# Token experts of a vision tower in full 128-column blocks, with the skip projection and x-hat moved earlier in the step

## The chip, the cores and the metric

The program runs on the 8 cores of one Trainium2 chip. The batch of 64 images is split evenly: each core computes 8 images on its own, and no core talks to another. The time is that of the slowest core, in microseconds (us) on the device. Engines are named as the profile names them: PE (TensorE matmuls), PEld (its weight loads), DVE (VectorE), ACT (ScalarE), POOL (GpSimd) and SP (SyncE, which issues most DMAs).

## The reference, cut to what matters

The tower has a patch embedding, a test-time-training (TTT) attention, a layer of four token experts with top-1 routing, a causal attention and a layer of soft experts. The change touches the experts, the TTT layer's output projection, and the order in which the three are computed. All is fp32, with D = 192 and 196 tokens an image.

```
h = patches @ W.T                                          # token embedding
xn = layernorm(h)
q, k, v = xn @ qkv_weight.T + bias                         # 12 heads of 16
Z1 = k @ W1 + b1                                           # per head
x_hat = (Z1 - mean) / sqrt(var + 1e-6); grad = f(x_hat, v - k, gamma, beta, eta)
W1n, b1n = W1 - k.T @ grad, b1 - sum(grad)                 # one step on the whole image
Z1_bar = layernorm(q @ W1n + b1n) * gamma + beta
h = h + (q + Z1_bar) @ proj_weight.T + proj_bias
x = layernorm(h)
idx = argmax(x @ router_w + router_b)                      # over 4 experts
hid = gelu(x @ w1[e] + b1[e]); y = hid @ w2[e] + b2[e]     # for all e
h = h + x + sum over e of (idx == e) * y[e]
...                                                        # causal attention, then soft experts
```

## The kernel before, in words

**Tiling.** An image's 196 tokens are 2 tiles of 98 (`TT`, `TP`); its 192 features are 2 chunks of 96 (`DC`, `DP`). Token-major tensors have 98 partitions, feature-major ones 96, or 97 where a row of ones carries a bias. An fp32 matmul of the program stands in the trace as two instructions on PE (each with its weight load on PEld), a transpose as one.

**Stages.** The first part of the program (`token_stages`) is a pipeline over images: in step s, image f = s is embedded, normalised and projected, image m = s - 1 goes through the TTT update and its output projection, and image n = s - 2 through the token experts. After step 7 a straight stretch finishes image 7's TTT, the experts of image 6 (`before`) and 7 (`last`), interleaved with the causal attention of image 0. Then come the attention of the other images (`att.body`) and the soft experts (`experts`), which the change leaves alone. Steps 1 to 4 also hold small pieces of preparation for the attention (`PIECES`, `attention.prepare` on DVE).

**Order.** Each engine's order is written out by hand in a `body(f, m, n)`, one for PE, ACT, DVE and POOL, called for each step. Engines run their own lists in order and wait on semaphores (`wait_ge`), so an instruction that waits holds back all that stands behind it on its engine. `Steps` counts the steps of DVE's own dependent chains.

**Experts of image n.** `m_turn_x` (4 transposes) makes the normalised image feature-major in bank YB, ACT's `m_xnT_out` copies it, `router` (L516) makes the four logits, and `hidden(n, e)` (L527) makes expert e's hidden layer as 2 output chunks of 96 columns by 2 input chunks: 4 matmuls of 196 columns. `gelu` (L696) is one ACT instruction an expert. `output(n, e)` (L541) is 2 token tiles by 2 hidden chunks: 4 matmuls of 192 columns into YB; DVE's `add_expert` (L908) adds it into `acc`, weighted by `chosen`, which DVE's `choose` (L887 to L897) makes from the logits. There is one output bank, so `output(n, e)` waits for the `add_expert` of e - 1. The biases of both layers ride in row 97 of the weights.

**TTT of image m.** DVE's `x_hat` (L802) opens the step; POOL's `gamma2_xh`, DVE's `less_target`, POOL's `g_xh` and DVE's `grad_in` follow; PE's `gradient` (L472) goes into bank GB, DVE's `new_w1` (L835 to L842) makes the new weights, PE's `zbar` (L482) uses them, ACT squares it, DVE's `zbar_variance` sums it, POOL's `zbar_root` (L332) takes the power -1/2, DVE's `normalise_zbar` (L853) scales, PE's `turn_zb` transposes, ACT's `zbT_out` (L686) copies, and `project_out` (L495, L496 for the skip part from the input, L501 for the rest) fills GB once more, which `add_residual` (L859) adds to h.

**Image f.** `embed` (L424), `turn_x` (L91), `project_z` (L440, 384 columns), `project_kl` (L440, 204 columns, bank KL), and POOL's `z_root` for the scale of the x-hat of the next step.

## Time and profile before

| what | value |
|---|---|
| time, median of 3 runs | 764.68 us (763.45 to 766.02) |
| the profiled execution | 763.0 us |
| its span, slowest core (core 0) | 760.8 us |
| spans of the 8 cores | 751.9 to 760.8 us |
| PE busy | 690.4 us, 91% of the span |
| DVE, ACT, POOL busy | 60%, 41%, 23% |
| chain that ended last, by engine | PE 64%, DVE 19%, DMA 5%, POOL 4%, ACT 4% |
| mean granted TensorE clock, by core | 0.942 to 0.958 |

The span is the time from a core's first to its last instruction; the 2.2 us between the span and the execution's own time lie outside it. Busy shares are means over stages with different limits, so each step is read by itself: the timeline lists an engine's instructions in order of time, merged where equal ones follow each other, with the idle time ahead of them and what ended it; the windows give each engine's busy time in a stretch, with PE's granted clock as a share of 2.4 GHz in the column behind the busy times (then DMA share and GB/s; 1.00 is the upper of its two levels, 0.50 would be the lower, 1.2 GHz). On PE the reported length of a matmul includes the end of its pipeline, so the pace of a run of matmuls is read from their starts.

### The profile page before, as it was taken

Reading aid. Unit: us, or ns where it says so; the run is one execution under the profiler, and the core shown is the slowest. Engines: PE = TensorE matmul, PEld = TensorE weight load, DVE = VectorE, ACT = ScalarE, POOL = GpSimd, SP = SyncE. Lnnn points to the kernel's source line nnn. Section 1 sums busy time; section 2 is a strip of 40 time slices with the busy share of each in tenths; the row PEclk is TensorE's granted clock in tenths of the full one; section 3 lists DMA queues with packets and bytes.
Section 4 is the critical chain, followed back from the end, with each engine's and each line's share of the span. In section 5 each row is a group of like instructions: output and inputs, shape, how many; then the busy total and the mean of one; then the engine's idle time right before and its main releaser. Section 6 shows DMA issues by size and latency. Waiting matters only on the chain.

```text
span 760.8 us, 13595 instructions; the slowest of 8 cores (751.9 to 760.8 us)
## 1 busy us (share of the span) xinstructions
PE 690.4 (91%) x5160; PEld 603.7 (79%) x5160; DVE 454.1 (60%) x1416; ACT 311.9 (41%) x854; POOL 172.9 (23%) x174
## 2 busy tenths in 40 slices
PE   4587999999988989999999999987889989999995
PEld 3456887888887767888878788776879989999995
DVE  5347567665776455888888888768553323423326
ACT  1132333343331633666666666575433323132211
POOL 2342653554342000111111111011100111001112
PEclk9867998999999877999999999999779999999999
DMA  8300000000000045000101010110675999999422
GB/s 196 69 1 11 12 1 12 12 1 1 0 2 0 1 144 179 2 32 12 43 1 44 1 43 2 43 42 1 183 233 142 273 277 310 299 291 300 102 63 64
DMA packets 44858, 65.50 MB, mean 86 GB/s; under 512 B 2641, under 2 KB 35191, under 8 KB 44504
## 3 DMA queue, kind: packets, MB, share of 16 engines
q1 hardware_dynamic: 35210, 58.19, 26.7%
q10 hardware_dynamic: 9584, 6.45, 4.2%
q8 instruction: 41, 0.67, 0.4%
q14 instruction: 23, 0.19, 0.1%
HBM read 50.84 MB, written 7.50 MB: 77 GB/s over the span
## 4 chain that ended last, share of the span: by engine, by line
PE 64%; DVE 19%; DMA 5%; POOL 4%; ACT 4%; issue 3%; SPq 0%; POOLq 0%; DVEq 0%; ACTq 0%
PE psum L2278 7%; PE psum L2247 5%; PE psum L2287 5%; PE psum L1553 5%; PE psum L440 5%; PE psum L1409 4%; PE psum L527 4%; PE psum L1599 4%; DMA expw_x<-slots 3%; PE psum L541 3%; PE psum L2253 3%; PE psum L1479 2%; PE psum L1466 2%; ACT ad_weights L1699 2%; PE psum L91 2%
## 5 line engine op out<-in xcount | busy, mean ns | idle before, releaser
L2356 ACT ACTIVATE exp_hid<-psum,expw_vectors 128x128 f32<-128x128 f32 x192 | 51.4, 399 | 111.2 <-PE psum L2253 111.2
L1699 ACT ACTIVATE ad_weights<-psum,ad_npk 98x98 f32<-98x98 f32 x192 | 56.2, 397 | 30.0 <-DVE ad_npk L1845 29.9
L1355 POOL TENSOR_TENSOR ad_s_rstd<-ad_s_veps,ad_mhalf 128x2 f32<-128x2 f32 x32 | 22.6, 707 | 178.9 <-DVE ad_s_veps L1939 178.9
L2211 POOL TENSOR_TENSOR exp_y_tile<-exp_y_tile,exp_b 128x768 f32<-128x768 f32 x14 | 23.2, 1680 | 153.7 <-DMA exp_y_tile<-exp_y 153.7
L527 PE MATMUL psum<-tm_m_xnT,tm_moe 97*96 97x196 f32 (+1 forms) x256 | 54.2, 365 | 0.0
L2396 DVE COPY exp_y<-psum 128x384 f32<-128x384 f32 x32 | 17.9, 558 | 60.6 <-PE psum L2278 60.6
L1553 PE MATMUL psum<-ad_d_xnT,ad_phi 96*128 96x196 f32 x256 | 52.5, 352 | 0.6 <-ACT ad_d_xnT L1726 0.6
L1599 PE MATMUL psum<-ad_d_xn,ad_d_weights 98*128 98x193 f32 x256 | 49.5, 336 | 1.6 <-ACT ad_slot_in L1746 1.6
L541 PE MATMUL psum<-tm_moe,tm_hidT 97*98 97x192 f32 (+1 forms) x256 | 47.5, 327 | 1.1 <-DVE tm_logits L882 1.1
L527 PEld LDWEIGHTS psum<-tm_m_xnT,tm_moe 97*96 97x96 f32 (+1 forms) x256 | 45.3, 182 | 2.7 <-issue 0.3
L332 POOL TENSOR_TENSOR tm_zrstd<-tm_zvar,tm_mhalf 98x24 f32<-98x24 f32 x8 | 33.3, 4162 | 60.3 <-DVE tm_zvar L777 60.3
L2287 PE MATMUL psum<-exp_y_tile,mix_weights 128*98 128x193 f32 x256 | 46.3, 330 | 0.7 <-DVE exp_acc L2413 0.7
L1599 PEld LDWEIGHTS psum<-ad_d_xn,ad_d_weights 98*128 98x128 f32 x256 | 42.2, 192 | 5.7 <-issue 4.4
L1553 PEld LDWEIGHTS psum<-ad_d_xnT,ad_phi 96*128 96x128 f32 x256 | 44.7, 201 | 2.1 <-ACT ad_d_xnT L1726 0.8
L2278 PE MATMUL psum<-expw_w,exp_hid 128*128 128x192 f32 x264 | 46.1, 328 | 0.0
L541 PEld LDWEIGHTS psum<-tm_moe,tm_hidT 97*98 97x98 f32 (+1 forms) x256 | 41.6, 166 | 4.7 <-issue 4.5
L440 PE MATMUL psum<-tm_w_in,tm_xnT 96*98 96x384 f32 (+3 forms) x128 | 43.1, 492 | 2.1 <-DVEq L976 2.1
L2278 PEld LDWEIGHTS psum<-expw_w,exp_hid 128*128 128x128 f32 x264 | 43.2, 190 | 0.5
L2287 PEld LDWEIGHTS psum<-exp_y_tile,mix_weights 128*98 128x98 f32 x256 | 41.0, 165 | 2.3 <-issue 1.0
L1842 DVE TENSOR_REDUCE ad_peak<-psum 98x9 f32<-98x882 f32 x32 | 34.4, 1074 | 8.3 <-PE psum L1470 8.3
L1409 PE MATMUL psum<-ad_w_in,ad_xnT 96*98 96x192 f32 (+3 forms) x128 | 38.1, 432 | 0.0
L1746 ACT ACTIVATE ad_slot_in<-psum,ad_s_shift,ad_s_rstd 128x192 f32<-128x192 f32 x64 | 29.7, 526 | 19.9 <-POOL ad_s_shift L1369 19.9
(247 smaller groups left out, 1482.4 us busy)
## 6 DMA issues: line engine op xcount, KB each, us to landing
expw_w<-in_soft_w SPq DMA_DIRECT2D x23, 1152.0 KB, 14.8
exp_w<-in_soft_w SPq DMA_DIRECT2D x9, 1152.0 KB, 13.1
expw_x<-slots SPq DMA_DIRECT2D x16, 384.0 KB, 12.9
exp_y_tile<-exp_y ACTq DMA_DIRECT2D x64, 96.0 KB, 7.9
slots<-ad_slot_in SPq DMA_DIRECT2D x7, 768.0 KB, 3.2
tm_xp<-in_patches SPq DMA_DIRECT2D x8, 196.0 KB, 2.6
out<-exp_acc SPq DMA_DIRECT2D x8, 147.0 KB
tm_moe<-in_moe SPq DMA_DIRECT2D x1, 1155.0 KB
```

The lines of the kernel that those rows point to most:

```text
L440: mm = nc.tensor.matmul(o, xnT[f.b][0:K, c, t * TP:(t + 1) * TP], w_in[0:K, c, lo:hi], start=c == 0, stop=c == 1)
L527: mm = nc.tensor.matmul(HB[e % 2][0:DP, o * TOKENS:(o + 1) * TOKENS], w_1[0:K, c, e, o * DP:(o + 1) * DP], m_xnT[0:K, c], start=c == 0, st ...
L541: mm = nc.tensor.matmul(YB[0:TP, t * D:(t + 1) * D], hidT[e][0:K, c, t * TP:(t + 1) * TP], w_2[0:K, c, e], start=c == 0, stop=c == 1)
L1409: mm = nc.tensor.matmul(o, xnT[0:K, c, t * TP:(t + 1) * TP], w_in[0:K, c, lo:hi], start=c == 0, stop=c == 1)
L1553: mm = nc.tensor.matmul(ps[0:128, cols_bank(n, q), s * TOKENS:(s + 1) * TOKENS], phi[:, c, (2 * q + s) * 128:(2 * q + s + 1) * 128], d_xnT ...
L1599: mm = nc.tensor.matmul(ps[0:128, sums_bank(n, q), s * (D + 1):(s + 1) * (D + 1)], d_weights[q % 2][:, t, s * 128:(s + 1) * 128], d_xn[n % ...
L1699: ins = nc.scalar.activation(weights[:, j, columns], ps[0:TP, j, columns], ACT.Exp, bias=npk[:, h, t:t + 1])
L1842: nc.vector.tensor_reduce(peak[:, group, 2:2 + CAUSAL // TP], ps[0:TP, 0:GH, 0:CAUSAL].rearrange("p h (b k) -> p h b k", k=TP), AX_X, ALU. ...
L2247: nc.tensor.matmul(out_at(m, e), w_1[k % W1_BUFS][:, e, m * 128:(m + 1) * 128], xT_a[k % 2][:, e], start=m == 0, stop=False, skip_group_ch ...
L2278: mm = nc.tensor.matmul(ps[0:ROWS, bank, parity * D:(parity + 1) * D], hid[k % 2][:, m, e], w_2[k % W2_BUFS][:, e, m], start=m == 0, stop= ...
L2287: mm = nc.tensor.matmul(ps[0:TP, bank, t * (D + 1):(t + 1) * (D + 1)], mix_weights[:, n, tile, tokens], y_tile[tile % Y_BUFS][:, n], start ...
L2356: ins = nc.scalar.activation(hid[k % 2][:, m, e], ps[0:128, HIDS[e], m * ROWS:(m + 1) * ROWS], ACT.Gelu, bias=b_1[:, k * GE + e, m:m + 1])
```

## The change

**Experts.** The four hidden layers of 192 columns are laid out as 6 blocks of 128 columns: blocks 0, 2, 3 and 5 are the first 128 columns of an expert (`WHOLE`), blocks 1 and 4 hold the last 64 columns of two experts each. Inputs are split 128 + 64 instead of 96 + 96. `hidden_blocks` multiplies the 128 input rows into one block; `hidden_pairs` does the 64 remaining input rows of two blocks from the upper and the lower half of the partitions, with `m_xnT` holding these 64 rows twice (so `m_turn_x` has six transposes). `outputs(n, pair)` makes two experts at once into two banks: 128 hidden rows each, then the two halves of the shared block. Hidden biases go to `gelu`'s bias operand, router bias to DVE's read of the logits, and output biases become a matmul of the transposed choice (`turn_chosen`, `chosenT_out`, `bias`, `add_bias`), ahead of the outputs. `gelu` is six ACT instructions instead of four.

**Skip projection.** The part of the output projection that reads the input (`skip_out`) stands behind `gradient` and goes into the bank of the key projection, KL (for image 7 into GB), where the rest follows. So `project_kl` moves to the end of the step and waits until DVE has read the sum (`h_added`).

**x-hat.** `x_hat(f)` moves from the head of the next step to the end of its own step, ahead of the last two `add_expert`. On DVE `new_w1` also moves ahead of `normalise` and the attention pieces, `read_logits` and `choose` behind them, and `zbar_variance` ahead of `residuals`; on ACT `zbar_squares` moves ahead of `xnT_out`, the squares of z are split from `z_out`.

```diff
+KA = 128
+KB = D - KA
+BLOCKS = EXPERTS * D // 128
+WHOLE = (0, 2, 3, 5)
...
+    def out_bank(m):
+
+        return GB if m.n == IMAGES - 1 else KL
...
+            if f.n is not FIRST:
+                pe.wait_ge(h_added, f.n)
...
-        def project_out(m):
+        def skip_out(m):
 
...
+                o, ts = out_bank(m)[0:TP, t * D:(t + 1) * D], slice(t * TP, (t + 1) * TP)
...
+
+        def project_out(m):
+
             pe.wait_ge(zbT_done, m.n + 1)
...
+            for t in range(TT):
+                a_at, b_at = (slice(c * TOKENS + t * TP, c * TOKENS + (t + 1) * TP) for c in range(2))
+                nc.tensor.transpose(YB[:, a_at], m_xn[:, t, 0:KA], ident[0:TP, 0:TP])
+                nc.tensor.transpose(YB[:, b_at], m_xn[:, t, D - 2 * KB:D], ident[0:TP, 0:TP])
+                mm = nc.tensor.transpose(YB[0:KB, b_at], m_xn[:, t, KA:D], ident[0:TP, 0:TP])
+            mm.then_inc(m_xnT_psum, 1)
...
+            return HB[b % 2][:, b // 2 % 2 * TOKENS:(b // 2 % 2 + 1) * TOKENS]
...
+        def hidden_pairs(pairs):
+
+            for i in pairs:
+                for half in range(2):
+                    rows = slice(half * KB, (half + 1) * KB)
+                    nc.tensor.matmul(block_out(2 * i + half), w_1b[rows, i], m_xnT[rows, 1],
+                                     start=i % 2 == 0, stop=False, skip_group_check=True)
+
+        def hidden_blocks(blocks):
+
+            for b in blocks:
+                mm = nc.tensor.matmul(block_out(b), w_1a[:, b], m_xnT[:, 0], start=False, stop=True, skip_group_check=True)
+            mm.then_inc(hid_psum, 1)
+
+        def hidden(n):
+
+            pe.wait_ge(m_xnT_done, 2 * n.n + 1)
+            if n.n is not FIRST:
+                pe.wait_ge(y_used, n.n * Y_USES)
+            hidden_pairs((0, 1))
+            hidden_blocks((0, 2))
+            hidden_blocks((1, 3))
...
+            pe.wait_ge(gelu_done, n.n * BLOCKS + 4)
+            hidden_pairs((2,))
+            hidden_blocks((4,))
+            hidden_blocks((5,))
...
+        def turn_chosen(n):
+
+            pe.wait_ge(moe_steps, n.n * MOE_STEPS + CHOSEN_STEPS)
+            pe.wait_ge(logits_read, n.n + 1)
+            for t in range(TT):
+                mm = nc.tensor.transpose(YB[0:EXPERTS, t * TP:(t + 1) * TP], chosen[:, t], ident[0:TP, 0:TP])
+            mm.then_inc(logits_psum, 1)
...
+        def bias(n):
+
+            pe.wait_ge(m_xnT_done, 2 * n.n + 2)
+            pe.wait_ge(gelu_done, n.n * BLOCKS + 5)
+            for t in range(TT):
+                mm = nc.tensor.matmul(HB[0][0:TP, t * D:(t + 1) * D], chosenT[:, t * TP:(t + 1) * TP], moe_part["b_2"][0:EXPERTS],
+                                      start=t == 0, stop=True, skip_group_check=True)
+            mm.then_inc(y_psum, 1)
...
+            shared = (1, 4)[pair]
+            places = ((YB, WHOLE[2 * pair]), (HB[1 - pair], WHOLE[2 * pair + 1]))
+            for out, b in places:
+                for t in range(TT):
+                    nc.tensor.matmul(out[0:TP, t * D:(t + 1) * D], hidT[:, b, t * TP:(t + 1) * TP], w_2[:, b],
+                                     start=t == 0, stop=False, skip_group_check=True)
...
+                for half, (out, b) in enumerate(places):
+                    rows = slice(half * KB, (half + 1) * KB)
+                    mm = nc.tensor.matmul(out[0:TP, t * D:(t + 1) * D], hidT[rows, shared, t * TP:(t + 1) * TP], w_2[rows, shared],
+                                          start=False, stop=True, skip_group_check=True)
             mm.then_inc(y_psum, 1)
...
-            if n is not None and n.n == FIRST: pe.wait_ge(moe_in, 32)
+            if n is not None and n.n == FIRST: pe.wait_ge(moe_in, 16)
+            if n is not None: hidden(n)
             if n is not None: router(n)
-            if n is not None: hidden(n, 0)
-            if n is not None: hidden(n, 1)
             if m is not None: gradient(m)
-            if n is not None: output(n, 0)
+            if m is not None: skip_out(m)
+            if m is not None: zbar(m)
             if f is not None and f.n is not FIRST: turn_x(f)
-            if n is not None: hidden(n, 2)
-            if m is not None: zbar(m)
+            if n is not None: last_hidden(n)
+            if n is not None: turn_chosen(n)
             if f is not None: project_z(f)
-            if n is not None: output(n, 1)
-            if n is not None: hidden(n, 3)
-            if n is not None: output(n, 2)
-            if f is not None: project_kl(f)
+            if n is not None: bias(n)
+            if n is not None: outputs(n, 0)
             if m is not None: turn_zb(m)
             if m is not None: project_out(m)
-            if n is not None: output(n, 3)
+            if n is not None: outputs(n, 1)
+            if f is not None: project_kl(f)
...
+            if n is not None: m_xnT_out(n)
             if m is not None: q_out(m)
-            if n is not None: m_xnT_out(n)
             if f is not None and f.n is not FIRST: h_out(f)
-            if n is not None: gelu(n, 0)
-            if n is not None: gelu(n, 1)
+            if n is not None and n.n == FIRST: act.wait_ge(moe_in, 16)
+            if n is not None: gelu(n, 1, (0, 2))
+            if n is not None: gelu(n, 2, (1, 3))
+            if m is not None: zbar_squares(m)
             if f is not None and f.n is not FIRST: xnT_out(f)
-            if n is not None: gelu(n, 2)
-            if m is not None: zbar_squares(m)
+            if n is not None: gelu(n, 3, (4,))
+            if n is not None: gelu(n, 4, (5,))
+            if n is not None: chosenT_out(n)
+            if f is not None: z_squares(f)
+            if m is not None: zbT_out(m)
             if f is not None: z_out(f)
-            if n is not None: gelu(n, 3)
-            if m is not None: zbT_out(m)
             if f is not None: kl_out(f)
...
+        def add_bias(n, own):
+
+            dve.wait_ge(y_psum, n.n * 3 + 1)
+            own.settle()
+            flat = acc[:].rearrange("p t d -> p (t d)")
+            nc.vector.tensor_tensor(flat, flat, HB[0][0:TP, 0:TT * D], ALU.add).then_inc(y_used, 1)
+
+        def add_expert(n, e):
+
+            if e % 2 == 0:
+                dve.wait_ge(y_psum, n.n * 3 + e // 2 + 2)
+            dve.wait_ge(y_used, n.n * Y_USES + e + 1)
+            source = (YB, HB[1], YB, HB[0])[e]
...
-            if m is not None: x_hat(m)
             if n is not None: m_normalise(n)
+            if m is not None: less_target(m)
             if m is not None: coefficient(m, late)
-            if m is not None: less_target(m)
             if m is not None: grad_in(m, late)
             if f is not None and f.n is not FIRST: layernorm(f, early)
-            if n is not None: read_logits(n)
+            if m is not None: new_w1(m, late)
             if f is not None and f.n is not FIRST: normalise(f)
             for piece in PIECES.get(step, ()):
                 attention.prepare(dve, piece)
-            if m is not None: new_w1(m, late)
+            if n is not None: read_logits(n)
             if n is not None: choose(n, moe)
+            if m is not None: zbar_variance(m, late)
             if n is not None: residuals(n, moe)
-            if n is not None: add_expert(n, 0, moe)
-            if m is not None: zbar_variance(m, late)
             if f is not None: z_variance(f, early)
-            if n is not None: add_expert(n, 1, moe)
             if m is not None: normalise_zbar(m)
-            if n is not None: add_expert(n, 2, moe)
+            if n is not None: add_bias(n, moe)
+            if n is not None: add_expert(n, 0)
+            if n is not None: add_expert(n, 1)
             if m is not None: add_residual(m)
             if m is not None: m_layernorm(m, moe_own[m.n])
-            if n is not None: add_expert(n, 3, moe)
+            if f is not None: x_hat(f)
+            if n is not None: add_expert(n, 2)
+            if n is not None: add_expert(n, 3)
```

The host's packing of the weights (`moe_weights`) and the straight stretch for images 6 and 7 follow the same lines. The expert weights come by one DMA of 128 partitions instead of one of 96 and one of a single row.

PE's list in a step, from `zbar` (L482 before, L500 after) on; L91 is a transpose by the helper, `tm_hidT` the hidden layers, `tm_xnT` and `tm_w_in` the projections of image f. Before:

```order
L482 MATMUL psum<-tm_w_1n,tm_qT 98x96 x4
L440 MATMUL psum<-tm_w_in,tm_xnT 98x384 x4
L541 MATMUL psum<-tm_moe,tm_hidT 98x192 x4
L527 MATMUL psum<-tm_m_xnT,tm_moe 96x196 x4
L541 MATMUL psum<-tm_moe,tm_hidT 98x192 x4
L440 MATMUL psum<-tm_w_in,tm_xnT 98x204 x4
L91 MATMUL psum<-ident,tm_zb 96x98 x4
L495 MATMUL psum<-tm_w_qp,tm_xnT 98x192
```

After:

```order
L500 MATMUL psum<-tm_w_1n,tm_qT 98x96 x4
L91 MATMUL psum<-ident,tm_xn 96x98 x4
L545 MATMUL psum<-tm_m_xnT,tm_moe 128x196 x2
L551 MATMUL psum<-tm_m_xnT,tm_moe 128x196 x2
L586 MATMUL psum<-ident,tm_chosen 4x98 x2
L456 MATMUL psum<-tm_w_in,tm_xnT 98x384 x4
L594 MATMUL psum<-tm_moe,tm_chosenT 98x192 x2
L608 MATMUL psum<-tm_moe,tm_hidT 98x192 x4
L613 MATMUL psum<-tm_moe,tm_hidT 98x192 x4
L91 MATMUL psum<-ident,tm_zb 96x98 x4
L522 MATMUL psum<-tm_w_pg,tm_zbT 98x192 x4
```

The transposes of the choice (L586) now stand ahead of `project_z`, and between the transposes of `zb` and the matmuls that read their copy (L522) nothing is left.

DVE's list in step 2, around `new_w1` (L835 to L842 before, L918 to L925 after) and the attention piece (L1292, L1295 before; L1384, L1387 after). Before:

```order
L76 TENSOR_SCALAR tm_veps<-tm_mv 98x2
L882 COPY tm_logits<-psum 98x8
L82 TENSOR_SCALAR tm_xn<-h,tm_mv,tm_rstd 98x192 x2
L1292 TENSOR_REDUCE ad_phi_sum<-ad_slot_in 96x8 x3
L1292 TENSOR_REDUCE ad_phi_sum<-ad_d_weights 96x8
L1295 TENSOR_SCALAR ad_phi_sum<-ad_phi_sum 96x32
L835 TENSOR_REDUCE tm_gsum<-psum 97x12
L837 SCALAR_TENSOR_TENSOR tm_gc<-tm_gsum,psum 97x192
L840 TENSOR_TENSOR tm_gc<-tm_gc,tm_ttt_weights 97x192
L842 TENSOR_TENSOR tm_w_1n<-tm_ttt_weights,tm_gc 97x192
L887 TENSOR_REDUCE tm_top<-tm_logits 98x2
```

After:

```order
L76 TENSOR_SCALAR tm_veps<-tm_mv 98x2
L918 TENSOR_REDUCE tm_gsum<-psum 97x12
L920 SCALAR_TENSOR_TENSOR tm_gc<-tm_gsum,psum 97x192
L923 TENSOR_TENSOR tm_gc<-tm_gc,tm_ttt_weights 97x192
L925 TENSOR_TENSOR tm_w_1n<-tm_ttt_weights,tm_gc 97x192
L82 TENSOR_SCALAR tm_xn<-h,tm_mv,tm_rstd 98x192 x2
L1384 TENSOR_REDUCE ad_phi_sum<-ad_slot_in 96x8 x3
L1384 TENSOR_REDUCE ad_phi_sum<-ad_d_weights 96x8
L1387 TENSOR_SCALAR ad_phi_sum<-ad_phi_sum 96x32
L965 TENSOR_TENSOR tm_logits<-psum,tm_moe 98x8
L971 TENSOR_REDUCE tm_top<-tm_logits 98x2
```

The new weights now stand ahead of the piece, the choice still behind it, and with it the reading of the logits.

DVE's list at the end of a step, from `normalise_zbar` (L853 before, L936 after) to the normalising of the experts' input for the next step (L82). Before:

```order
L853 TENSOR_TENSOR tm_zb<-psum,tm_zrstd 98x384
L908 SCALAR_TENSOR_TENSOR tm_acc<-psum,tm_chosen,tm_acc 98x192 x2
L859 TENSOR_TENSOR h<-h,psum 98x384
L865 MEMSET tm_m_veps 98x2
L69 BN_STATS tm_m_stats<-h 98x6 x2
L71 MEMSET tm_m_veps 98x2
L73 BN_AGGR tm_m_mv<-tm_m_stats 98x2 x2
L76 TENSOR_SCALAR tm_m_veps<-tm_m_mv 98x2
L908 SCALAR_TENSOR_TENSOR h<-psum,tm_chosen,tm_acc 98x192 x2
L802 TENSOR_TENSOR tm_xh<-tm_zt,tm_grstd 98x192 x2
L82 TENSOR_SCALAR tm_m_xn<-h,tm_m_mv,tm_m_rstd 98x192 x2
```

After:

```order
L936 TENSOR_TENSOR tm_zb<-psum,tm_zrstd 98x384
L988 TENSOR_TENSOR tm_acc<-tm_acc,psum 98x384
L998 SCALAR_TENSOR_TENSOR tm_acc<-psum,tm_chosen,tm_acc 98x192 x4
L942 TENSOR_TENSOR h<-h,psum 98x384
L948 MEMSET tm_m_veps 98x2
L69 BN_STATS tm_m_stats<-h 98x6 x2
L71 MEMSET tm_m_veps 98x2
L73 BN_AGGR tm_m_mv<-tm_m_stats 98x2 x2
L76 TENSOR_SCALAR tm_m_veps<-tm_m_mv 98x2
L885 TENSOR_TENSOR tm_xh<-tm_zt,tm_grstd 98x192 x2
L998 SCALAR_TENSOR_TENSOR tm_acc<-psum,tm_chosen,tm_acc 98x192 x2
L998 SCALAR_TENSOR_TENSOR h<-psum,tm_chosen,tm_acc 98x192 x2
```

x-hat (L885) now stands two `add_expert` earlier, and three `add_expert` more stand between `zb` and the next image's experts.

## Rows read from the trace of the kernel before

**Rows 1.** The page: each engine's busy time, share of the span and count.

```profile
PE 690.4 (91%) x5160; PEld 603.7 (79%) x5160; DVE 454.1 (60%) x1416; ACT 311.9 (41%) x854; POOL 172.9 (23%) x174
```

**Rows 2.** Windows: steps 1 to 4, 6, then image 6; stretch, length, busy times, clock.

```profile
27.34:54.61 27.27, 16.95 (x73) 12.70 (x72) 10.79 (x38) 6.26 (x18) 14.25 (x7) 0.69 0.03 8
54.61:87.48 32.87, 28.45 (x151) 23.97 (x149) 20.50 (x63) 10.04 (x21) 15.48 (x9) 0.84 0.03 7
87.48:113.14 25.66, 23.93 (x149) 20.91 (x148) 17.14 (x58) 9.36 (x19) 13.08 (x8) 1.00 0.03 9
113.14:141.46 28.32, 26.56 (x151) 23.78 (x150) 17.60 (x58) 9.36 (x19) 13.43 (x8) 0.88 0.03 8
166.20:190.94 24.74, 23.70 (x151) 21.01 (x149) 16.02 (x57) 9.36 (x19) 11.91 (x7) 1.00 0.00 1
215.67:247.00 31.33, 26.55 (x183) 23.10 (x182) 22.64 (x75) 6.92 (x13) 8.51 (x7) 1.00 0.00 1
```

**Rows 3.** PE's timeline in step 6: start, length, line, operands, count, idle before.

```profile
168.89 0.54 PE L91 MATMUL psum<-ident,tm_m_xn 98*96 98x98 f32 x4 [0.55 <-DVE tm_m_xn L82]
...
170.72 2.89 PE L527 MATMUL psum<-tm_m_xnT,tm_moe 97*96 97x196 f32 x16
173.85 0.93 PE L472 MATMUL psum<-tm_g,tm_k 98*97 98x96 f32 x8 [0.24 <-DVE tm_g L829]
175.03 1.52 PE L541 MATMUL psum<-tm_moe,tm_hidT 97*98 97x192 f32 x8 [0.26 <-DVE tm_logits L882]
...
186.69 0.50 PE L91 MATMUL psum<-ident,tm_zb 98*96 98x98 f32 x4
...
189.63 1.47 PE L541 MATMUL psum<-tm_moe,tm_hidT 97*98 97x192 f32 x8
190.94 1.50 PE L462 MATMUL psum<-tm_xnT,tm_ttt_weights 97*96 97x196 f32 x8
```

**Rows 4.** PE's timeline in the soft experts: 128-row and 64-row matmuls.

```profile
710.56 2.84 PE L2247 MATMUL psum<-exp_xT_a,expw_w 128*128 128x128 f32 x24
713.33 1.61 PE L2253 MATMUL psum<-exp_xT_b,expw_w 64*128 64x128 f32 x24
714.87 1.55 PE L2287 MATMUL psum<-exp_y_tile,mix_weights 128*98 128x193 f32 x8
```

**Rows 5.** Source L2253: shortest, median and longest of its 64-row matmuls, ns.

```profile
L2253 PE MATMUL psum<-exp_xT_b,expw_w x288: 272/272/373, 563.6 to 714.7; 64*128 64x128 f32 x144
```

**Rows 6.** DVE's timeline in step 6: new weights, choice, variance.

```profile
176.22 0.35 DVE L835 TENSOR_REDUCE tm_gsum<-psum 97x12 f32<-97x192 f32 x1
...
177.66 0.15 DVE L887 TENSOR_REDUCE tm_top<-tm_logits 98x2 f32<-98x8 f32 x1
...
179.11 0.55 DVE L876 TENSOR_TENSOR tm_acc<-h,tm_m_xn 98x384 f32<-98x384 f32 x1
```

**Rows 7.** ACT's and POOL's timelines in step 6: copy of zb, root of its variance.

```profile
187.22 0.48 ACT L686 COPY tm_zbT<-psum 96x392 f32<-96x392 f32 x1 [2.54 <-PE psum L91]
181.27 4.16 POOL L332 TENSOR_TENSOR tm_zrstd<-tm_zvar,tm_mhalf 98x24 f32<-98x24 f32 x1 [5.67 <-DVE tm_zvar L777]
```

**Rows 8.** PE's timeline: `zbar` and `project_z` in steps 1 and 2.

```profile
42.95 1.65 PE L482 MATMUL psum<-tm_w_1n,tm_qT 97*98 97x96 f32 x8 [2.40 <-DVE tm_w_1n L842]
...
71.28 1.64 PE L482 MATMUL psum<-tm_w_1n,tm_qT 97*98 97x96 f32 x8 [2.54 <-DVE tm_w_1n L842]
72.72 5.33 PE L440 MATMUL psum<-tm_w_in,tm_xnT 97*98 97x384 f32 x8
```

**Rows 9.** DVE's timeline: normalise and attention pieces of steps 2 and 3.

```profile
64.97 0.67 DVE L82 TENSOR_SCALAR tm_xn<-h,tm_mv,tm_rstd 98x192 f32<-98x192 f32 x2 [0.75 <-POOL tm_rstd L332]
65.55 3.06 DVE L1292 TENSOR_REDUCE ad_phi_sum<-ad_slot_in 96x8 f32<-96x512 f32 x3
...
69.71 0.35 DVE L835 TENSOR_REDUCE tm_gsum<-psum 97x12 f32<-97x192 f32 x1
...
97.48 1.22 DVE L1300 TENSOR_TENSOR ad_phi<-ad_phi,ad_phi_sum 96x1024 f32<-96x1024 f32 x1
```

193 lines of the change are left out of this document (105 added, 88 removed).

## The prediction

> **What bounds the kernel now.** I read the page first, then the token stage step by step: the windows, PE's timeline of one quiet step, and DVE's, ACT's and POOL's lists beside it. The page says that PE is busy for 91% of the span [rows 1]. The reader should not take that for "each matmul removed is time", but look at a step. In step 6, at full clock (1.00), PE is busy for 23.70 of 24.74 us, DVE for 16.02 and POOL for 11.91 [rows 2]. PE's list has three waits there: 0.55 us for the normalised input of the experts, 0.24 for the gradient's input, 0.26 for the logits [rows 3]. Reported idle time leaves out the end of the matmul before it (eight of L541 are 1.47 long, and the next row starts 1.31 after them [rows 3], so the end is 0.16 or a little more); from start to start the three are about 1.7. So the step is some 23.05 us of matmuls at their own pace and 1.7 of waits, and what leaves PE's list counts nearly in full, as long as DVE's chain keeps up.
>
> Three steps are longer. Step 2 takes 32.87 us, step 4 28.32, step 1 27.27, at granted clocks of 0.84, 0.88 and 0.69 [rows 2]. In step 2 PE waits 2.54 us for the new weights, and the eight matmuls behind that wait take 5.33 us instead of the 2.75 or so that their columns need at the pace of the 192-column ones: twice the 1.31 of L541, about 2.62 [rows 3, 8]. So PE had fallen to its lower clock, 1.2 GHz, for a while after a wait, and such a fall costs about 2.6 us. All steps are followed by work that PE bounds too, and nothing later waits for a fixed time, so I let a gain of the token stage pass to the end in full.
>
> **The change part by part.** Each program matmul is two instructions.
>
> *Hidden layers.* Before: 32 instructions an image at about 0.166 us (16 of L527 are 2.89 long [rows 3]; less an end of some 0.23, over 16), 5.31 us. After: 6 blocks, so 12 instructions over 128 rows and 12 over 64. The wider weights cost next to nothing by the nearest row: 24 matmuls with 128 by 128 weights and 128 columns are 2.84 long, with 0.27 for the last one 0.112 from start to start [rows 4, 5]; scaled to 196 columns that is 0.171, and I keep 0.166. The 64-row halves pair up in the soft experts: 24 of them, upper and lower half in turn, take 1.61 us, one full duration of 0.272 and 23 starts of 0.058 [rows 4, 5], about half of 0.112. So 12 x 0.166 + 12 x 0.083 = 2.99, a gain of 2.32.
>
> *Outputs.* Before: 32 at 0.164 (1.31 for eight [rows 3]) = 5.25. After: 16 whole at 0.164 and 16 halves at 0.082 = 3.93, a gain of 1.32.
>
> *Added on PE.* Bias matmul, 4 x 0.164 = 0.66; two more transposes of the input and two of the choice at 0.085 (0.54 for four, less the end of 0.2 [rows 3]) = 0.34. Router, skip, `zbar`, projections: same instructions elsewhere. Net: -2.32 - 1.32 + 0.66 + 0.34 = -2.64 us an image.
>
> *Changes between row heights.* The new list goes from whole rows to halves or four rows and back six times a step: two hidden groups, router, bias, two output groups, 12 changes. The first 64-row matmul of a run is up to 0.373 long instead of 0.272 [rows 5], so 0.10; and 24 at half of 0.112 would take 1.34, while the next run starts after 1.54 [rows 4], 0.20 for two changes. I take 0.10, 1.2 us a step. Bounds: nothing, where the change lies in a wait, and one whole duration of 0.27, 3.2 a step. The Trainium skill (TensorEngine Tiling (Array Packing), Key Properties) says that changing the tiling mode drains the TensorE, which speaks against this change. Taken as a whole matmul's duration each time, the sum by that rule would be the 764 of the second rival below; the first long matmul of each run [rows 5] agrees that a change costs something, at 0.10.
>
> *Waits removed.* The experts' input: x-hat (L802) is ahead of the last two `add_expert` now, and PE has 0.5 us more of list ahead of it than DVE needs, so the 0.55 goes. The gradient: same chain, x-hat earlier, PE later by the six transposes; 0.24 goes. The logits: outputs are far behind, 0.26 goes. Together the 1.7.
>
> *Waits added.* (a) `zbar` had more work between it and the gradient. DVE's four operations take 1.44 us from the start of the first to the start of what follows [rows 6], plus about 0.3 for the end of the gradient and the signals; between stands only the skip projection, eight at 0.164. 1.75 - 1.31 = 0.45. (b) Between the transposes of `zb` and their readers nothing stands: transposes start at 186.69, ACT's copy ends at 187.70 [rows 3, 7], 1.05 with the signal, less the 0.33 of the transposes: 0.7. (c) `turn_chosen` holds `project_z` behind DVE's `normalise` (0.67 [rows 9]), the reading and the choice (1.45 [rows 6]): 2.3 us after the new weights, against `zbar`, `turn_x` and the last hidden blocks on PE, some 0.7 + 0.35 + 1.2 with changes. About even, 0. (d) `project_kl` waits for DVE's sum, two `add_expert` and a half ahead of it: hidden by the second pair of outputs. (e) `zb` needs the choice, then POOL's 4.16 [rows 7] between DVE operations of the forms in rows 6, some 1.4 together: 5.6. On PE `project_z`, bias and the first outputs, with their changes 5.9, stand against that. Even.
>
> So a quiet step: 23.05 - 2.64 + 1.2 + 0.45 + 0.7 = 22.8, 1.9 less than 24.74. DVE gains one instruction of about 0.55 (`add_bias`) and stays near 16.5 us. ACT gains three small ones under PE's matmuls. The expert weights' DMA costs nothing: already in step 1 the DMA share is 0.03 [rows 2], a step ahead of the first use.
>
> *Over the program.* Steps 5 to 7: 3 x 1.9 = 5.8. Steps 3 and 4 have a piece on DVE, 1.22 us in step 3 [rows 9], now ahead of the choice, and since (c) is even it lengthens the step in full: 24.0 each; with one clock fall of 2.6 between the two and 0.4 for POOL's piece, 51.0 against 25.66 + 28.32, a gain of 3.0. Step 2: the piece is 4.16 (65.55 to 69.71 [rows 9]), 22.8 + 4.2, and I leave the clock fall behind such a wait, 2.6: 29.6, a gain of 3.3. Step 1: the new weights no longer stand behind `normalise` and a piece, which is most of the 2.40 that PE waits there [rows 8]; some goes to slower paths behind it, 2.0 gained, bounds 0 and 2.4. Images 6 and 7 outside the loop: PE is busy for 26.55 of 31.33 us and DVE for 22.64 [rows 2], so I count only the net work, 2.64 - 1.2 = 1.4 each, 2.8, bounds 0 and 5.3.
>
> Sum: 5.8 + 3.0 + 3.3 + 2.0 + 2.8 = 16.9. The profiled execution took 763.0 us, 1.7 less than the median of 764.68; 763.0 - 16.9 + 1.7 gives 747.8, so **748 us**.
>
> **The rivals.**
>
> *Changes are free.* If the 12 changes lie in waits, 1.2 x 8 images more is gained: 738. For it: some stand right behind a wait. Against: PE waits little, and the row shows 0.10.
>
> *Each change is a whole drain.* 0.27 instead of 0.10 for 12 changes is 2.0 a step, 16 in all: 764, no change. Against: rows 4 and 5; for it: matmuls of four rows are not in them. (It is the rule of the Trainium skill named above, at its harshest.)
>
> *The clock falls in each step.* New waits of 0.45 and 0.7 stand within 8 us of each other. If each of seven more stretches loses 2.6: 766, within 0.3%. Against: step 6 has three waits and a clock of 1.00 [rows 2, 3].
>
> *Halves that do not pair (slower).* The soft experts' halves run in long alternating runs of 24; here they come 4 to 8 at a time. The place is `hidden_pairs` and the halves of `outputs`, 28 instructions an image. At the full pace of 0.166 the gain shrinks by 2.3 an image, to 766; if each alternation also pays the 0.10 of a change, by 5.1, to **789**. It decides from a start-to-start of some 0.15 us a half. Against: the row's 0.058 for 128 columns.
>
> That the moves do nothing is no rival by itself: without them the step would still shed PE work.
>
> **How the numbers follow.** Forecast 0.72, free changes 0.13, whole drains 0.06, clock 0.05, halves 0.04. A measurement of this kernel can tell about 0.3%, 2.3 us, from no change. Faster: the first two and a little of the drains, 0.87; same: 0.07; slower: 0.06. Range: down to the free changes, 737; up to the forecast with two more clock falls (5.2), nothing for images 6 and 7 (2.8) and half of the step-1 gain, plus part of the drains: 760.
>
> **What would show it.** In the profile after: quiet steps of 22.8 us with PE waiting at `zbar` (0.3 to 0.5) and at the readers of `zb` (0.5 to 0.7) and nowhere for the experts' input; L613 and L545 at half the pace of L608 and L551; a wait of about 4 us at L586 in step 2 and 1.2 in steps 3 and 4. The prediction is wrong if the quiet step is above 24, if PE waits elsewhere for DVE (then DVE's chain through POOL's root is the bound), or if stages behind the token stage give the gain back.

## The result, and the profile of the changed kernel

The changed kernel is slower, by 0.7%: its median is 769.7 us, that of the kernel before in the same session 763.3, ratio 1.0073 with a 95% interval of 1.0049 to 1.0096. In some executions, whatever the kernel, a die shows a lower clock and takes longer; these are left out of the ratios and of all times and differences below, and without them the changed kernel's median is 768.9 us. The forecast was 748, with 737 to 760 as its range, so it was wrong, in sign too. The profiled execution took 771.7 us; its slowest core (core 7) has a span of 769.4.

The page's busy row of the changed kernel answers to [rows 1]:

```profile
PE 695.7 (90%) x5160; PEld 589.5 (77%) x5160; DVE 457.9 (60%) x1419; ACT 314.8 (41%) x878; POOL 174.0 (23%) x174
```

PE has less to do a step, and yet the busy time of the slowest core rose from 690.4 to 695.7: as many instructions (5160) took longer, and that is the first sign that the clock is the matter. The windows of core 7 show where, for steps 1 to 4, step 6, then image 6 and image 7 outside the loop; they answer to [rows 2] (stretch, length, busy times, granted clock):

```profile
26.12:57.96 31.84, 21.01 (x74) 15.29 (x73) 14.20 (x50) 4.36 (x12) 16.79 (x10) 0.60 0.03 7
57.96:95.22 37.26, 32.64 (x150) 24.07 (x148) 20.63 (x61) 11.62 (x26) 15.18 (x9) 0.70 0.02 6
95.22:119.61 24.39, 22.80 (x149) 18.19 (x148) 17.63 (x59) 9.54 (x22) 13.14 (x6) 1.00 0.04 10
119.61:144.01 24.40, 22.81 (x150) 18.14 (x149) 18.28 (x59) 9.54 (x22) 13.66 (x10) 1.00 0.03 9
167.53:191.05 23.52, 22.63 (x149) 18.25 (x148) 16.50 (x58) 9.42 (x22) 12.07 (x8) 1.00 0.00 1
214.58:244.45 29.87, 25.89 (x184) 20.52 (x182) 21.46 (x68) 8.04 (x19) 6.82 (x5) 0.99 0.00 1
244.45:306.88 62.43, 55.83 (x350) 41.56 (x349) 26.53 (x79) 23.63 (x62) 2.09 (x3) 0.65 0.32 99
```

The window of image 7 on core 0 of the kernel before, of which the forecast had no row:

```profile
247.00:299.64 52.64, 48.93 (x352) 38.06 (x350) 25.98 (x78) 22.80 (x59) 2.09 (x3) 0.77 0.38 117
```

Read over all eight cores of each profiled execution (a step runs from one `project_q` to the next; image 7 from its `m_turn_x` to the first transposes for the slots), medians with lowest and highest:

| stretch, us | before | after | change | forecast |
|---|---|---|---|---|
| step 1 | 27.5 (27.3 to 27.7) | 31.9 (29.6 to 32.3) | +4.4 | -2.0 |
| step 2 | 29.6 (29.6 to 32.9) | 33.7 (31.1 to 37.3) | +4.1 | -3.3 |
| steps 3 and 4 together | 54.0 | 48.8 | -5.2 | -3.0 |
| steps 5 to 7, each | 24.73 | 23.52 | -1.21 | -1.9 |
| image 6 | 34.7 (31.3 to 38.0) | 31.3 (29.9 to 32.8) | -3.4 | -1.4 |
| image 7 | 52.6 (49.4 to 54.2) | 62.3 (55.2 to 62.6) | +9.7 | -1.4 |
| first transposes for the slots to the end | 457.4 | 457.5 | +0.1 | 0 |

So the change gains 12 us in the stretches that run quietly and loses 18 in three: step 1, step 2 and image 7. In all three the granted clock is lower than before: 0.60, 0.70 and 0.65 on core 7, against 0.69, 0.84 [rows 2] and 0.77 on core 0 of the kernel before. The step 2 of that core was the long one; on the other seven it took 29.6 us. The rows behind the three losses follow.

**Step 1.** The lower clock of this step is not new: in both kernels it starts while PE waits some 7 us for the first gradient's input (7.14 on core 7, 7.00 on core 0 before). What is new is that on core 7 it lasts to the end of the step. The wait of 2.40 us at `zbar` [rows 8] is gone, as forecast. But from the transposes of zb on, PE's timeline on core 7 has three waits where core 0 of the kernel before had none, and the key projection (L456, 204 columns) stands at the end, at the lower clock:

```profile
36.06 1.62 PE L490 MATMUL psum<-tm_g,tm_k 98*97 98x96 f32 x8 [7.14 <-DVE tm_g L912]
...
50.14 0.89 PE L91 MATMUL psum<-ident,tm_zb 98*96 98x98 f32 x4 [1.91 <-DVE tm_zb L936]
51.60 2.88 PE L522 MATMUL psum<-tm_w_pg,tm_zbT 96*98 96x192 f32 x8 [0.57 <-ACT tm_zbT L757]
55.13 3.04 PE L456 MATMUL psum<-tm_w_in,tm_xnT 97*98 97x204 f32 x8 [0.65 <-DVE h L942]
```

**Step 2.** On DVE of core 7 the piece (L1384, a fourth reduction follows it) holds the choice back until 74.0:

```profile
68.12 3.04 DVE L1384 TENSOR_REDUCE ad_phi_sum<-ad_slot_in 96x8 f32<-96x512 f32 x3
...
73.84 0.16 DVE L978 TENSOR_TENSOR tm_chosen<-tm_chosen,tm_left 98x2 f32<-98x2 f32 x1
```

and PE waits 3.71 us for it. Behind the wait everything runs at half pace for 19 us: eight of L608 take 2.88 and 2.77 us where step 6 has 1.54 and 1.47:

```profile
74.06 0.48 PE L586 MATMUL psum<-ident,tm_chosen 98*4 98x98 f32 x2 [3.71 <-DVE tm_chosen L978]
74.34 5.33 PE L456 MATMUL psum<-tm_w_in,tm_xnT 97*98 97x384 f32 x8
...
81.12 2.88 PE L608 MATMUL psum<-tm_moe,tm_hidT 128*98 128x192 f32 x8
...
89.59 2.77 PE L608 MATMUL psum<-tm_moe,tm_hidT 128*98 128x192 f32 x8
...
93.75 1.63 PE L456 MATMUL psum<-tm_w_in,tm_xnT 97*98 97x204 f32 x8
```

On cores 4 and 5 the same wait (3.72 on core 4) is followed by less than 4 us of it, and their step 2 takes 31.1 and 31.2.

**Image 7.** PE's timeline, then DVE's. The router now stands behind the first hidden blocks and ends at 251.5; DVE reads the logits, chooses, sums, and only then normalises the attention's input (L82), on which PE's transposes wait. The clock was low already behind an earlier wait of 1.62 us and goes low again with this one:

```profile
250.99 0.51 PE L569 MATMUL psum<-tm_moe,tm_m_xnT 64*98 64x4 f32 x4
254.39 0.89 PE L91 MATMUL psum<-ident,ad_xn 98*96 98x98 f32 x4 [2.89 <-DVE ad_xn L82]
```

```profile
251.53 0.17 DVE L965 TENSOR_TENSOR tm_logits<-psum,tm_moe 98x8 f32<-98x8 f32 x1 [4.55 <-PE psum L569]
...
253.67 0.66 DVE L82 TENSOR_SCALAR ad_xn<-h,ad_mv,ad_rstd 98x192 f32<-98x192 f32 x2
```

**A quiet step.** PE's timeline of step 6, which answers to [rows 3]:

```profile
170.76 0.94 PE L545 MATMUL psum<-tm_m_xnT,tm_moe 64*128 64x196 f32 x8
171.63 1.59 PE L551 MATMUL psum<-tm_m_xnT,tm_moe 128*128 128x196 f32 x8
...
176.40 0.93 PE L500 MATMUL psum<-tm_w_1n,tm_qT 97*98 97x96 f32 x8 [0.32 <-DVE tm_w_1n L925]
...
181.76 0.89 PE L594 MATMUL psum<-tm_moe,tm_chosenT 4*98 4x192 f32 x4
182.57 1.54 PE L608 MATMUL psum<-tm_moe,tm_hidT 128*98 128x192 f32 x8
184.05 0.90 PE L613 MATMUL psum<-tm_moe,tm_hidT 64*98 64x192 f32 x8
...
185.99 1.54 PE L522 MATMUL psum<-tm_w_pg,tm_zbT 96*98 96x192 f32 x8 [0.57 <-ACT tm_zbT L757]
```

Here the mechanism works as forecast: eight 64-row matmuls take 0.82 us from start to start (184.05 to 184.87), eight 128-row ones 1.48; the three old waits are gone and the two new ones stand where they were expected.

### The profile page after: what moved, and what is told of

It reads as the page before. It is cut to its first block, busy times and chain, and to the rows that moved or that the text cites. A ratio compares the mean times of both kernels' runs of the same rounds, so it can differ in the third digit from the quotient of the medians.

```text
span 769.4 us, 13605 instructions; the slowest of 8 cores (751.4 to 769.4 us)
## 1 busy us (share of the span) xinstructions
PE 695.7 (90%) x5160; PEld 589.5 (77%) x5160; DVE 457.9 (60%) x1419; ACT 314.8 (41%) x878; POOL 174.0 (23%) x174
## 3 DMA queue, kind: packets, MB, share of 16 engines
q1 hardware_dynamic: 35240, 58.28, 26.4%
## 4 chain that ended last, share of the span: by engine, by line
PE 72%; DVE 14%; DMA 5%; ACT 4%; issue 2%; POOL 2%; SPq 0%; POOLq 0%; ACTq 0%; DVEq 0%
PE psum L2370 7%; PE psum L2379 6%; PE psum L456 5%; PE psum L2339 5%; PE psum L1645 5%; PE psum L1501 4%; PE psum L1691 4%; DMA expw_x<-slots 3%; PE psum L608 3%; PE psum L2345 3%; PE psum L1571 3%; PE psum L551 2%; PE psum L1558 2%; PE psum L522 2%; ACT ad_weights L1791 2%
## 5 line engine op out<-in xcount | busy, mean ns | idle before, releaser
L456 PE MATMUL psum<-tm_w_in,tm_xnT 96*98 96x384 f32 (+3 forms) x128 | 44.7, 504 | 3.3 <-DVEq L1067 2.1
L348 POOL TENSOR_TENSOR tm_zrstd<-tm_zvar,tm_mhalf 98x24 f32<-98x24 f32 x8 | 34.7, 4343 | 54.0 <-DVE tm_zvar L860 54.0
L1571 PE MATMUL psum<-ident,ad_weights 98*98 98x98 f32 x288 | 36.3, 265 | 2.5 <-ACT ad_weights L1791 0.9
L456 PEld LDWEIGHTS psum<-tm_w_in,tm_xnT 96*98 96x98 f32 (+1 forms) x128 | 24.1, 199 | 18.7 <-issue 13.5
L348 POOL TENSOR_TENSOR tm_grstd<-tm_gvar,tm_mhalf 98x24 f32<-98x24 f32 x8 | 33.3, 4160 | 20.9 <-DVE tm_gvar L860 20.9
L1838 ACT ACTIVATE ad_slot_in<-psum,ad_s_shift,ad_s_rstd 128x192 f32<-128x192 f32 x64 | 29.9, 529 | 19.8 <-POOL ad_s_shift L1461 19.8
L2339 PE MATMUL psum<-exp_xT_a,expw_w 128*128 128x128 f32 x288 | 36.2, 285 | 0.7 <-ACT exp_hid L2448 0.7
```

Source lines behind the costliest of these rows:

```text
L348: nc.gpsimd.tensor_tensor(out[:], x[:], mhalf[:, 0:x.shape[1]], ALU.pow).then_inc(done, 1)
L456: mm = nc.tensor.matmul(o, xnT[f.b][0:K, c, t * TP:(t + 1) * TP], w_in[0:K, c, lo:hi], start=c == 0, stop=c == 1)
L1571: mm = nc.tensor.transpose(ps[0:TP, j, columns], weights[:, j, columns], ident[0:TP, 0:TP])
L2339: nc.tensor.matmul(out_at(m, e), w_1[k % W1_BUFS][:, e, m * 128:(m + 1) * 128], xT_a[k % 2][:, e], start=m == 0, stop=False, skip_group_ch ...
```

## The experiments

The theory after this first reading, called W in the expectations: what PE waits for, in three places, is cheap in itself, but the granted clock goes down with it, or does not come back, for 4 to 20 us. Its rivals: DVE is the bound, so that a moved piece only moves the wait (D); the new forms of matmul keep the clock down themselves (F); the stretch of image 7 has a worse order in general (O). Times are medians; the ratio stands against the kernel before on the same chip, except for e2, which had none. That kernel took 763.1 to 764.9 us on the chips of these runs, so a difference of a us or two between runs of different chips says nothing.

### e1: the pieces behind the choice

```diff
-            for piece in PIECES.get(step, ()):
-                attention.prepare(dve, piece)
             if n is not None: read_logits(n)
...
             if n is not None: residuals(n, moe)
+            for piece in PIECES.get(step, ()):
+                attention.prepare(dve, piece)
```

> The changed kernel with the attention pieces of steps 1 to 4 moved on DVE from ahead of the reading of the logits to behind the residuals, so that the choice no longer waits for them. Theory W (a wait on PE at the transposes of the choice, L586, and the fall of the granted clock that follows it, cost steps 2 to 4): the 3.7 us wait in step 2 goes, and the clock of that step is 1.00; step 2 is 24 us instead of 31 to 37 (slowest core 37.3), steps 3 and 4 are 23.5 to 24.0 instead of 24.4; the whole is 8 to 12 us faster than the changed kernel, 757 to 762. Rival D (DVE is the bound, the piece only moves its delay): PE waits 2 to 4 us for zb at its transposes instead, and step 2 stays above 28. Rival F (the 64-row and 4-row matmuls themselves keep the clock down): the wait goes, but the clock in step 2 still falls below 0.9, step 2 about 30.

756.9 us, ratio 0.9894 (0.9862 to 0.9926), 12.0 less than the changed kernel. Step 2 takes 24.2 to 25.8 us on the eight cores, step 3 23.95, step 4 23.53. The windows of step 2 and 3 on core 3, the slowest:

```profile
56.77:82.56 25.79, 24.79 (x150) 19.82 (x148) 20.41 (x61) 11.48 (x26) 12.91 (x6) 0.92 0.03 9
82.56:106.51 23.95, 22.85 (x149) 18.16 (x148) 18.30 (x59) 9.40 (x22) 15.58 (x10) 1.00 0.03 10
```

The wait at L586 is gone and none of 2 to 4 us comes up for zb. The piece is the same work on the same engine; it now lies beside POOL's root. So D falls for this place, and F too: the same matmuls run at 1.00 once nothing stops PE (the 0.92 of step 2 is what step 1 leaves behind).

### e2: the key projection of step 1 back ahead of zb

```diff
-        return GB if m.n == IMAGES - 1 else KL
+        return GB if m.n == IMAGES - 1 else YB if m.n == FIRST else KL
...
-            if f.n is not FIRST:
+            if f.n >= 2:
                 pe.wait_ge(h_added, f.n)
...
+            if n is None and m is not None: project_kl(f)
             if m is not None: turn_zb(m)
...
-            if f is not None: project_kl(f)
+            if f is not None and (n is not None or m is None): project_kl(f)
```

> The changed kernel with the key projection of step 1 put back ahead of the transposes of zb; for that image 0's output projection goes into the bank YB, which is idle in step 1. Theory W (in step 1 the key projection was what PE did while POOL took the root, and moving it behind the sum opened three waits of 1.9, 0.6 and 0.65 us and left PE at its lower clock): the waits of 1.9 and 0.65 go, step 1 is 28 to 29.5 us instead of 31.8, and the clock rises in it above 0.65; whole time 2 to 4 us less than the changed kernel. Rival X (step 1 is long because of the moved x-hat and new weights): step 1 stays within 1 us of 31.8.

The four executions, 761.9 to 836.6 us, scatter too much to price this move in the whole time; the step tells more. Step 1 takes 26.4 to 27.0 us, less than W's 28 and a little less than before the change. PE's timeline on core 2: the 16 matmuls of both projections now run through, the clock comes back within them (7.04 us for what took 5.44 and 3.04 in two parts), and the waits are 0.30 and 0.57:

```profile
42.92 7.04 PE L456 MATMUL psum<-tm_w_in,tm_xnT 97*98 97x384 f32 x16 [0.57 <-ACT tm_xnT L722]
50.27 0.54 PE L91 MATMUL psum<-ident,tm_zb 98*96 98x98 f32 x4 [0.30 <-DVE tm_zb L937]
51.38 1.54 PE L522 MATMUL psum<-tm_w_pg,tm_zbT 96*98 96x192 f32 x8 [0.57 <-ACT tm_zbT L758]
```

Step 2, unmended, now takes 31.3 to 38.5, so not all of the 5 us in step 1 reaches the end.

### e3: the attention's normalising ahead of the choice, for image 7

```diff
         att.layernorm(1)
+        att.normalise(1)
         read_logits(last)
         choose(last, moe)
         residuals(last, moe)
-        att.normalise(1)
```

> The changed kernel with one DVE piece of the straight stretch moved: the attention's normalising of image 1 stands ahead of the reading of image 7's logits, no longer behind the choice. Theory W: the 2.9 us wait of PE for the attention's input (L91, 254 us) goes; from the transposes of image 7's expert input to the first slot transposes (L91 of the attention dispatch), 55 to 62 us on the cores of the changed kernel and 49 to 55 before, is 52 to 57; 5 to 7 us less in all, 763 to 765. Rival O (the stretch is longer because the expert matmuls come in larger blocks between the attention's, so that the attention's own chain is late): the wait moves to the copies of the weights and the stretch stays at 60 or more. Rival F (the clock stays down by the form of the matmuls): 2.9 us gained and no more.

762.0 us, ratio 0.9964 (0.9939 to 0.9988). One line of DVE's list, 6.8 us. The stretch takes 53.5 to 58.3 us instead of 55.2 to 62.6 (medians 53.8 and 62.3), the 2.89 us wait is gone; core 7's window:

```profile
243.28:296.79 53.51, 48.34 (x351) 36.14 (x349) 26.53 (x79) 23.15 (x62) 2.09 (x3) 0.75 0.37 115
```

On this core that is 8.9 us less for a wait of 2.9: the clock went from 0.65 to 0.75, and PE's busy time from 55.83 to 48.34 us with the same matmuls. The price is not fixed: with the wait, core 3 of the changed kernel took only 55.2; without it, core 0 of e3 still took 58.3. A part of the wait did move, as O said, to the copies of the weights, where core 7 of the changed kernel had none:

```profile
258.22 1.72 PE L1571 MATMUL psum<-ident,ad_weights 98*98 98x98 f32 x9 [1.14 <-ACT ad_weights L1791]
```

But O's stretch of 60 or more did not come, on any core, and the waits behind this one stayed as they were, so O falls as the cause of the loss.

### e4: the three together

> The three moves together. Theory W: the sum of the single gains, 15 to 22 us under the changed kernel: 748 to 755, with PE's granted clock at 0.95 or more on most cores; faster than the kernel before by 1 to 2%. Rivals D, F, O: within 5 us of the changed kernel, not faster than the kernel before.

750.3 us (the 751.9 of later expectations counts every execution), ratio 0.9820 (0.9775 to 0.9864): 18.5 us less than the change as it was made, and faster than the kernel before. The clock of 0.95 or more on most cores came on three of the eight (0.938 to 0.959). The cause of the loss is with that shown: three orders of work that leave PE waiting, two on DVE (the piece ahead of the choice, the choice ahead of the attention's input) and one on PE, which lost the work beside POOL's root. The single gains, 12.0 in e1, 6.8 in e3 and some 5 in step 1 of e2, sum to more than the three give together; each time is that of the slowest core, which isn't the same one each time, and which part of the overlap is due to that stays open.

### e5 to e7: the parts of the change by themselves

e5 adds to e4 cover for the two waits left in a quiet step (and two small moves in the straight stretch):

```diff
-            if n is not None: router(n)
             if m is not None: gradient(m)
-            if m is not None: skip_out(m)
-            if m is not None: zbar(m)
+            if n is not None: router(n)
+            if m is not None: skip_out(m, (0,))
             if f is not None and f.n is not FIRST: turn_x(f)
+            if m is not None: zbar(m)
...
             if m is not None: turn_zb(m)
+            if m is not None: skip_out(m, (1,))
             if m is not None: project_out(m)
```

> The three moves, and on PE the two waits that are left in a quiet step covered: the router and the transposes of the next input stand between the gradient and zbar, the skip projection is split, one token tile ahead of zbar and one between the transposes of zb and their readers; DVE normalises the next image ahead of the new weights; in the straight stretch the last copy of q and k stands ahead of the last expert sum, and the statistics of image 2 behind a copy of weights. Theory W: the idle of 0.32 at zbar and 0.57 at the readers of zb (from start to start 0.47 and 0.79 beyond the matmuls) mostly goes, a quiet step takes 22.5 to 22.9 us instead of 23.52, the whole 5 to 8 us less than the three moves alone (751.9): 743 to 748. Rival C (each further change of the kind of matmul costs about as much as it covers): a quiet step of 23.2 or more. Rival D (DVE's chain then is the bound): PE waits for the gradient's input or for zb instead.

743.4 us, ratio 0.9762 (0.9725 to 0.9799). A quiet step is 22.98 us, a little above W's bound. One wait of 0.41 to 0.43 is left, at `zbar`: DVE's `normalise`, moved ahead of the new weights, delays them. And the clock falls in some steps behind that same wait: of the 24 steps 5 to 7 on eight cores, one took 24.62, the rest 22.97 to 22.99. In steps 3 and 4 the same wait is 0.82 to 0.90, and the clock falls behind it in 13 of 16 cases; the two steps take 52.6 us together, where e4 takes 47.5. Steps 5, 6 and 3 on core 0, windows:

```profile
128.76:151.74 22.98, 22.56 (x149) 18.25 (x148) 16.50 (x58) 9.39 (x22) 12.07 (x8) 1.00 0.03 11
151.74:176.36 24.62, 24.19 (x149) 19.30 (x148) 16.41 (x58) 9.50 (x22) 12.12 (x8) 0.93 0.00 1
76.07:103.78 27.71, 26.46 (x149) 20.06 (x148) 18.28 (x59) 9.50 (x22) 15.97 (x11) 0.88 0.03 8
```

So in the token stage e5 loses more than it gains. What it gains in the whole lies in image 7, which holds the two small moves: PE's waits of 1.62 and 2.21 us shrink to 0.84 and 1.19, and the stretch takes 47.3 us in the median instead of 54.1.

e6 is e4 with x-hat undone: on DVE `x_hat(m)` at the head of the step again, instead of `x_hat(f)` at the end.

> The three moves, with x-hat back at the head of the next step on DVE (this part of the change undone). If the early x-hat is what removed PE's waits for the experts' input and for the gradient, both come back, 0.3 to 0.9 us a step: quiet steps of 23.9 to 24.4 us, 3 to 7 us in all, 755 to 759. If the waits went for another reason (more work on PE ahead of them, the longer expert blocks), a quiet step stays at 23.52 and the time at 752.

747.2 us, ratio 0.9795 (0.9775 to 0.9814). Steps 4 to 7 take 23.52 to 23.53, as in e4, so in them the early x-hat is not what removed the old waits; that the longer list on PE ahead of them was is the reading left. In step 3 its place does count: the wait for the experts' input is 0.68 us instead of 0.21, the step 24.42 instead of 23.95. That the whole is not slower than e4 was not expected (the two intervals overlap). Four cores of e6 have an image-7 stretch of 51.2, and e4 has none under 53.6; whether that is x-hat's place or chance, these runs don't tell.

e7 is e1 and e3 with the skip projection undone (bank GB in all steps, `skip_out` behind `turn_zb`, `project_kl` ahead of it):

> The three moves, with the skip projection undone: it stands between the transposes of zb and their readers again, in the gradient's bank, and the key projection ahead of them in all steps, with no wait for the sum. At the readers of zb the 0.57 us wait goes (0.8 from start to start), at zbar the wait grows by the skip projection's 1.31 us, from 0.32 to about 1.6, as nothing else stands between the gradient and zbar. If the skip's place at zbar pays: a quiet step of about 24.0, the time 755 to 757. If the two waits weigh the same: 23.5 and 752. If a wait of 1.6 also brings the clock down in quiet steps: above 25 in steps 5 to 7 and over 765 in all.

767.8 us, ratio 1.0059 (1.0036 to 1.0083). The third of the expected cases came: PE waits 1.62 us at `zbar` and the clock falls in every quiet step, to 27.3 us. The wait on core 0 and eight of the z projection behind it (3.43 instead of 2.75), from PE's timeline, and the window of step 6:

```profile
173.52 1.65 PE L498 MATMUL psum<-tm_w_1n,tm_qT 97*98 97x96 f32 x8 [1.62 <-DVE tm_w_1n L923]
...
178.50 3.43 PE L456 MATMUL psum<-tm_w_in,tm_xnT 97*98 97x384 f32 x8
```

```profile
164.29:191.60 27.31, 25.63 (x150) 20.39 (x148) 16.49 (x58) 9.62 (x22) 12.11 (x8) 0.88 0.01 1
```

The waits alone would make it 23.52 + 1.30 - 0.79 = 24.0; the other 3.3 us is the clock. So moving the skip projection is worth 3.8 us in each quiet step, and step 1's loss is the other side of the same move: without it step 1 takes 26.9.

### e8: the piece moved in the kernel before

The kernel before, with `attention.prepare` moved on DVE from ahead of `new_w1` to ahead of `z_variance`.

> The kernel before, with its attention pieces of steps 1 to 4 moved on DVE from ahead of the new weights to ahead of the variance of z, nothing else. It tells how much of the gain of the three moves is not the change's. If the pieces made PE wait at zbar in steps 1 and 2 (2.4 and 2.5 us, a lower clock behind them): step 1 is 25 to 26 instead of 27.3, step 2 26 to 28 instead of 29.6 to 32.9, steps 3 and 4 25 instead of 25.7 to 28.3; the time 755 to 760. If they only move the delay (the third output waits for DVE's sum behind the piece): within 2 us of the kernel before.

761.1 us, ratio 0.9975 (0.9956 to 0.9995): the second case. Step 1 gains 2 us (25.5), but step 2 takes 31.5 instead of 29.6 in the median, since PE now waits for the sum of the expert outputs; PE's timeline on core 0:

```profile
72.70 2.85 PE L541 MATMUL psum<-tm_moe,tm_hidT 97*98 97x192 f32 x8 [2.64 <-DVE tm_acc L908]
```

So this move takes 0.25% off the kernel before, where e4 is 1.8% below it. Other places for the piece in the old list were not tried. Here D is right: behind the first sum, in a list where the outputs share one bank, the piece does not hide.

### e9: what a change between row heights costs

e4 with the output matmuls of a pair in another order, the same instructions with four more changes a step:

```diff
-            for out, b in places:
-                for t in range(TT):
+            for t in range(TT):
+                for out, b in places:
                     nc.tensor.matmul(out[0:TP, t * D:(t + 1) * D], hidT[:, b, t * TP:(t + 1) * TP], w_2[:, b],
                                      start=t == 0, stop=False, skip_group_check=True)
-            for t in range(TT):
                 for half, (out, b) in enumerate(places):
```

> The three moves, with the output matmuls of each pair in another order: for each token tile first the whole blocks of both experts, then the two halves, so that PE changes between 128-row and 64-row matmuls four times a step more, with the same instructions. It prices a change by itself. At the 0.10 us of the prediction a quiet step grows by 0.4, from 23.52 to 23.9; at the 0.17 that the count of step 6 gives (2.0 us over 12), by 0.7 to 24.2; at a whole matmul of 0.27, by 1.1 to 24.6; if changes are free and the runs are slower for another reason, it stays at 23.5. In the time: 2 to 6 us more than the 751.9 of the three moves.

755.4 us, ratio 0.9891 (0.9874 to 0.9909). Steps 5 to 7 take 24.22 or 24.23 us on all cores; the window of step 6 on core 0, at a clock of 1.00:

```profile
152.34:176.56 24.22, 23.33 (x150) 17.95 (x149) 16.59 (x58) 9.39 (x22) 12.07 (x7) 1.00 0.00 1
```

24.22 less 23.52 is 0.70 for four: 0.175 us a change.

### e10 and e11: the covers once more

e10 is e5 with DVE's `normalise` and PE's `turn_x` back behind the new weights and `zbar`, and the second half of the first hidden blocks behind the gradient:

```diff
             if m is not None: gradient(m)
+            if n is not None: hidden_blocks((1, 3))
             if n is not None: router(n)
             if m is not None: skip_out(m, (0,))
             if m is not None: zbar(m)
```

> The kernel of the covered waits (e5), with the order between gradient and zbar chosen anew: the new weights stand ahead of DVE's normalise again, the transposes of the next input behind zbar, and behind the gradient come the second half of the hidden blocks, the router and one tile of the skip projection, some 2.1 us of PE's work against a DVE chain of 1.75. Theory W: no wait at zbar (0.41 to 0.43 in e5), so no fall of the clock in quiet steps (some of e5's took 24.6 us instead of 23.0); a quiet step of 22.5 to 22.8 on every core, 741 to 744 in all. If a wait of 0.4 has nothing to do with those falls: steps of 24 or more are still there, and the time is that of e5, 745.

737.2 us, ratio 0.9653 (0.9606 to 0.9699), the fastest of all and below the 741 to 744 that was expected. The clock falls of e5 in steps 3 and 4 are gone but for one core: the two take 46.4 us instead of 52.6. Steps 5 to 7 take 22.34 or 22.35 us on all eight cores, and the window of step 6 on core 6 shows why: PE is busy for the whole of it.

```profile
145.39:167.74 22.35, 22.35 (x150) 18.24 (x148) 16.50 (x58) 9.51 (x22) 12.07 (x8) 1.00 0.00 1
```

e11 is e10 with x-hat undone as in e6.

> The same with x-hat back at the head of the next step. In e6 the quiet step did not change by it (23.52). Here the gradient stands 1.5 us earlier on PE, so the early x-hat may matter: DVE's chain to the gradient's input has x-hat's 0.63 us more ahead of it. If x-hat's place matters once PE is early: a wait of 0.3 to 0.8 us at the gradient, quiet steps of 23 to 23.4, 3 to 5 us more than with x-hat moved; if not: the same time within 2 us.

742.8 us, ratio 0.9726 (0.9709 to 0.9744). Now x-hat's place matters: PE waits about 1.06 us for the gradient's input, more than expected, and a quiet step takes 23.65. In three of the 24 steps 5 to 7 the clock falls as well. Steps 5 and 6 on core 3, windows, and the wait in step 6, PE's timeline:

```profile
124.18:147.82 23.64, 22.58 (x149) 18.17 (x148) 16.94 (x58) 9.52 (x22) 12.14 (x7) 1.00 0.04 10
147.82:174.69 26.87, 25.81 (x149) 20.61 (x148) 16.94 (x58) 9.74 (x22) 12.18 (x7) 0.87 0.00 1
```

```profile
153.92 0.93 PE L490 MATMUL psum<-tm_g,tm_k 98*97 98x96 f32 x8 [1.06 <-DVE tm_g L916]
```

### e12: the wait moved on PE alone

The changed kernel, with `turn_chosen` behind `project_z` on PE and DVE's list as it was.

> The changed kernel with one thing moved on PE alone: the transposes of the choice stand behind the projection of z and no longer ahead of it; DVE's list, with the piece ahead of the choice, is as in the change. Theory W (what costs is that PE stands still for 3.7 us): the wait there shrinks to about 1 us in step 2 and to nothing in steps 3 and 4, though DVE is as late as before; 1 to 2 us of wait comes up at zb; step 2 takes 26 to 29 us instead of 31 to 37, the time is 5 to 9 us less than the changed kernel's. Rival D (DVE's lateness itself is the cost): the wait only moves to zb, step 2 stays at 30 or more and the time at 766 to 770.

764.0 us, ratio 1.0007 (0.9990 to 1.0024): 4.9 less than the changed kernel, just short of the 5 to 9 that W said, but step 2 takes 27.9 to 31.6, mostly above 30, as D said. PE's timeline on core 7: of the 3.71 us, 1.15 is left at the choice and 1.83 comes up at zb.

```profile
75.04 0.33 PE L586 MATMUL psum<-ident,tm_chosen 98*4 98x98 f32 x2 [1.15 <-DVE tm_chosen L978]
...
80.79 0.54 PE L91 MATMUL psum<-ident,tm_zb 98*96 98x98 f32 x4 [1.83 <-DVE tm_zb L936]
```

So both are true in step 2: DVE's lateness goes on to the next reader as long as the piece is ahead of the variance, and the wait in pieces cost less clock here (0.88 in that step of core 7, where the changed kernel has 0.70; medians of step 2 over the cores 31.1 and 33.7 us). Only e1's order takes the delay itself away. A quiet step of e12 is 24.0, 0.5 worse, as the bias then waits for the copy of the choice (0.40).

## Why the prediction was wrong, step by step

**Hidden layers, outputs, pairing: right.** Counted from start to start, step 6 against [rows 3]: hidden 5.34 to 3.60, outputs 5.29 to 4.52, bias +0.81, transposes of the choice +0.17, of the input +0.13, router +0.08; net -1.32. The forecast's net work with its 12 changes was -2.64 + 1.2 = -1.44. The rival of halves that do not pair is refuted by L613.

**Changes between row heights, 12 at 0.10: mis-sized.** A change costs 0.175 (e9). The runs that the change did not touch pay as well, 0.07 to 0.10 each, because what stands ahead of them has another shape now (`zbar` takes 0.77 to the next start, where before 0.69; `project_z` 2.69 and 2.59): 0.5 a step, the gradient counted in. With the 0.12 by which the net above is short, the term measures some 1.8 us a step where the sum has 1.2 (if the rest of the net was right), and that is most of the 0.7 by which the quiet step missed 22.8. The two bounds of the term, 0 and 0.27 each, did hold it. The Trainium skill (TensorEngine Tiling (Array Packing), Key Properties) says that changing the tiling mode drains the TensorE; e9 agrees that each change costs, at two thirds of a whole matmul's 0.27; what happens inside the engine no run here shows.

**Waits removed and added in the quiet step: right in place, nearly in size.** 1.66 of the 1.7 went. 0.47 came at `zbar` (0.45 forecast) and 0.79 at the readers of zb (0.7). Why the old ones went was partly wrong: in a quiet step x-hat had no share in it (e6).

**"(d) `project_kl` ... hidden by the second pair of outputs": the step that failed in step 1.** It was argued for a full step and then applied to the whole program. In step 1 there are no experts, so no outputs to hide it; nor was anything else left on PE while POOL took the root. The work moved away was what PE did while `zb` was made; without it three waits stood there and the lower clock stayed. The gain of 2.0 became a loss of 4.4, and e2 gives all of it back.

**Step 2, "22.8 + 4.2, and I leave the clock fall behind such a wait, 2.6": the wait was right (3.71), its clock price was not.** It was read from one wait of 2.54 us in one place [rows 8] and taken as fixed. Behind 3.71 us it was anything from less than 4 us of lower clock (cores 4 and 5) to 19 (core 7). The gain of 3.3 was also taken from core 0's 32.87; on the seven cores with 29.6 the forecast's own 29.6 is no gain. Steps 3 and 4, with waits of 0.7 at the same place, had no fall, where one was forecast; they came out better than the forecast by 2.2.

**Image 7, "I count only the net work ... bounds 0 and 5.3": the step that cost most.** It was bounded by gains alone. Nothing excluded a loss: the change moves the router behind the sixteen instructions of the first hidden blocks, and DVE's list, in which the attention's input stands behind the choice, was not followed. The stretch grew by 9.7 us where 1.4 less was forecast, and e3 takes 8.5 of it back with one line.

**"a gain of the token stage pass to the end in full": right.** From the first transposes for the slots on, both kernels take the same, 457.4 and 457.5 us.

Of the rivals, the falling clock came nearest, but it was put into every step through the two small waits (where it did not come), not where PE lost its cover. That a whole wait of 4 us could bring a larger fall than one of 2.5 was never among the cases, so 0.87 for faster was too sure.

**Left open:** why the lower clock lasts less than 4 us on one core and 19 on another behind the same wait; and the difference of e6 to e4 in image 7. A kernel with the old expert blocks and the covers of e10 was not tried, so how much of 737 the blocks alone bring is known only from the count above: some 0.8 us a step.

## What to carry to other kernels

Before work is moved, write down for every phase of the pipeline, its first and last steps and the straight stretch behind it too, what stood beside which wait; a move that is free in a full step can uncover a wait where half of the work is absent. On an engine that has a clock to lose, a wait is not priced by its length: here taking away one of 2.9 us shortened a stretch by 8.5 us in the median, 8.9 on one core. And where a helper engine's list has a long piece with no reader in a hurry, it belongs behind the last short thing that the bound engine waits for, beside a long operation of a third engine: that alone was 12.0 us here, in a list whose outputs have two banks, and 2 in the old list, where the wait came up again (e8).

## What the runs showed of the hardware that was not expected

The same wait, in the same list, has two outcomes for the granted clock, and its length alone does not tell which. At `zbar`, a wait of 0.42 us brought it down in 1 of 24 cases (e5, steps 5 to 7), one of 0.82 to 0.90 in 13 of 16 (e5, steps 3 and 4), one of 1.62 in all 24 (e7). At the gradient, one of 0.81 did so in 2 of 16 (step 3 of e10 and e11) and one of 1.06 in 3 of 24 (e11, steps 5 to 7); at the choice, one of 0.70 in none of 16 (the changed kernel, steps 3 and 4). Even within step 3 alone it was 6 of 8 cores behind 0.84 to 0.90 at `zbar` and 2 of 16 behind 0.81 at the gradient. So something besides the length counts, the place in the list or what stands around it, and no run here separates the two. One fall cost 1.6 us in a quiet step of e5, 3.2 in e11, 3.3 in e7, and up to 10 in step 2 of the changed kernel. The Trainium skill (TensorE: Matmul & The Clock Gate, What's actually happening) says that how many matmuls of a kernel run at the lower clock before it rises varies from run to run. The cores here agree, and show how much it can be behind one wait of 3.7 us: step 2 takes 31.1 to 37.3 us in one execution.

A run of matmuls behind one of another shape cost 0.07 to 0.18 us more (step 6 and e9), and runs whose own code the change had not touched paid it too.
